# Attention and ternary feed-forward: one set of ternary weights with plain fp16 second pieces, and V products in two bursts of 256 queries

**Profiler page.** How to read it: one execution, slowest core, us unless ns; L and a number is a source line. 1 busy time by engine, 2 the same in 40 slices (tenths; PEclk the granted TensorE clock), 3 DMA queues, 4 the chain that set the end, 5 groups by cost and what they waited for, 6 DMA issues and landing times.

```text
span 866.5 us, 14132 instructions
## 1 busy us (share of the span) xinstructions
PE 795.6 (92%) x5068; PEld 248.9 (29%) x5068; DVE 761.0 (88%) x910; ACT 624.6 (72%) x1189; POOL 155.6 (18%) x231
## 2 busy tenths in 40 slices
PE   6548899999999999999999999999999999889886
PEld 3323422222222222222222222222222222235554
DVE  2557789999999999999999999999999997777777
ACT  3503468888888888888888888888888887754432
POOL 5311244430000000000000000000000340144443
PEclk9757769999999999999999999999999999999999
DMA  5423320111000000000000000000000000000001
GB/s 165 119 87 83 91 84 20 69 29 63 25 23 26 22 20 20 20 21 21 20 20 23 24 24 25 24 20 20 20 22 20 20 3 2 2 0 1 26 25 49
DMA packets 16877, 30.42 MB, mean 35 GB/s; under 512 B 4456, under 2 KB 12520, under 8 KB 16104
## 3 DMA queue, kind: packets, MB, share of 16 engines
q1 hardware_dynamic: 15688, 23.24, 8.2%
q10 hardware_dynamic: 1120, 6.29, 2.2%
HBM read 22.97 MB, written 5.77 MB: 33 GB/s over the span
## 4 chain that ended last, share of the span: by engine, by line
PE 75%; DVE 8%; ACT 6%; issue 5%; DMA 3%; SPq 1%; POOL 0%; ACTq 0%; POOLq 0%; DVEq 0%
PE ps L1047 29%; PE ps L1035 23%; PE ps L1001 10%; ACT prob L560 3%; PE ps L1149 3%; PE ps L1164 2%; PE ps L1068 2%; PE ps L974 2%; ACT acc_sb L549 2%; DVE mx L681 2%; DMA k_pieces<-pck 1%; DVE rest L805 1%; DVE rest L801 1%; DMA kop<-k_pieces 1%; DVE kop L761 1%
## 5 line engine op out<-in xcount | busy, mean ns | idle before, releaser
L681 DVE TENSOR_REDUCE mx<-ps 128x1 f32<-128x1024 f32 x512 | 603.7, 1220 | 33.4 <-PE ps L1001 27.2
L560 ACT ACTIVATE prob<-ps 128x512 f32<-128x512 f32 x1024 | 532.5, 605 | 107.7 <-PE ps L1035 107.5
L1035 PE MATMUL ps<-qop,kop 51*128 51x512 bf16 x1024 | 315.5, 386 | 8.8 <-ACT prob L560 5.2
L1047 PE MATMUL ps<-prob,vop 128*32 128x512 f32 x2048 | 273.4, 607 | 3.0
L1001 PE MATMUL ps<-kop,qop 48*128 48x512 f16 x1024 | 263.3, 393 | 13.5 <-DMA kop<-k_pieces 12.1
L1035 PEld LDWEIGHTS ps<-qop,kop 51*128 51x128 f16 x1024 | 77.9, 94 | 354.3 <-ACT prob L560 288.5
L398 POOL TENSOR_TENSOR mpc<-mx,zeros 128x16 bf16<-128x16 f32 x32 | 7.0, 220 | 535.0 <-DVE mx L681 535.0
L1001 PEld LDWEIGHTS ps<-kop,qop 48*128 48x128 bf16 x1024 | 51.6, 94 | 88.0 <-DVE mx L681 67.3
L1047 PEld LDWEIGHTS ps<-prob,vop 128*32 128x32 f32 x2048 | 40.7, 108 | 61.1 <-issue 42.8
L1149 PE MATMUL ps<-qop,upT 128*128 128x512 f16 x128 | 48.6, 379 | 9.4 <-DVE rest L801 9.3
L1149 PE MATMUL ps<-qop,upT_fine 128*128 128x512 f16 x128 | 48.5, 379 | 0.0
(11 more groups left out here) (107 smaller groups left out, 430.6 us busy)
## 6 DMA issues: line engine op xcount, KB each, us to landing
qop<-q_pieces SPq DMA_DIRECT2D x64, 192.0 KB
q_pieces<-pcs SPq DMA_DIRECT2D x16, 192.0 KB, 3.3
fraw<-in_L_ffn_W_up ACTq DMA_DIRECT2D x2, 1024.0 KB, 7.9
xr<-in_L_attn_x SPq DMA_DIRECT2D x4, 512.0 KB, 7.4
fraw<-in_L_ffn_W_gate ACTq DMA_DIRECT2D x2, 1024.0 KB, 5.0
fraw<-in_L_ffn_W_down ACTq DMA_DIRECT2D x2, 1024.0 KB, 7.5
kop<-k_pieces SPq DMA_DIRECT2D x8, 192.0 KB
out<-kop SPq DMA_DIRECT2D x3, 512.0 KB, 2.9
```

The costliest lines, as they stand in the source:

```text
L560: nc.scalar.activation(prob[:, t % PSLOTS, :], ps[:, 4 + slot_of(t) % 3, :], ACT.Exp, scale=SCALE).then_inc(prob_done, 1)
L681: v.tensor_reduce(mx[:, c % 2, p:p + 1], ps[:, 2 * (p % 2):2 * (p % 2) + 2, :], AX.XY, ALU.max, negate=True).then_inc(max_done, 1)
L1035: pe.matmul(ps[:, 4 + slot_of(t) % 3, :], kop[rows, b, HG * hg + j, key:key + P], qop[rows, c, j, :], start=True, stop=True).then_inc(scor ...
L1047: pe.matmul(ps[VW * j:VW * (j + 1), ACC, :], vop[:, b, key_tile(t), HG * hg + j, :], prob[:, t % PSLOTS, :], start=(group == 0), stop=(gro ...
```

**Old kernel.**

- time, median of 3 runs: 867.53 us (866.89 to 868.16)
- profiled execution: time, span: 868.3 us, 866.5 us
- TensorE busy (granted clock 1.00 from 160 to 840 us): 795.6 us, 92%
- VectorE busy: 761.0 us, 88%
- ScalarE busy: 624.6 us, 72%
- GpSimd busy: 155.6 us, 18%
- from 160 to 400 us: TensorE, VectorE, ScalarE busy: 236.77, 232.52, 203.50 us of 240
- from 780 to 820 us (feed-forward): TensorE, VectorE, ScalarE, GpSimd busy: 36.41, 30.65, 16.23, 17.88 us of 40

**Task.**

```python
q, k, v = x @ Wq.T, x @ Wk.T, x @ Wv.T            # heads of 8
scores = einsum('bsqhd,bthd->bqhst', qh, kh) / sqrt(8)
a_dot  = einsum('bqhst,bthd->bsqhd', softmax(scores), vh)
sigma  = elu(q)                                    # in groups of 64
a_mem  = sigma @ memory / (sigma @ memory_norm)
attn   = a_dot * (1 - w) + a_mem * w               # w = sigmoid(memory_weight)
x = layernorm(x + attn)

def ternary_quant(W):                              # -1, 0 or 1, times one scale
    scale = mean(abs(W)) + 1e-8
    return clip(round(W / scale), -1, 1) * scale
hidden = silu(x @ wu.T) * (x @ wg.T)               # wu, wg, wd: quantized weights
x = layernorm(x + hidden @ wd.T)
```

**Change tried.** Feed-forward part: the second copies of the weights, their scaling and GpSimd's scaling are gone. The first piece of the activations is now taken at 2048 times its value and that of the hidden values at half instead of 1/256, so that the plain difference is the second piece, in fp16, and meets the same weights. For activations VectorE makes it in one operation, for hidden values GpSimd does; VectorE's subtraction of hidden values is gone. The number of matmuls stays.

V products: a step's burst of four products over 512 queries becomes two bursts over 256 queries, one after the step's second score tile, one at its end. A tile counts as read after the second.

```diff
-FINE = 2.0 ** -11
-HID = 2.0 ** -8
+ZTOP = 2.0 ** 11
+HID = 2.0 ** -1
...
             def low_hidden(g, rs):
                 for rr in rs:
                     n = ER * g + rr
-                    pool.wait_ge(hrest_done, n + 1)
-                    pool.tensor_tensor(hp[:, g % 2, 1, rr, :], hid[n % 3][:, :], coarse[:, :].broadcast_to([P, HALF]), ALU.mult).then_inc(hlo_done, 1)
+                    pool.wait_ge(hhi_done, n + 1)
+                    pool.tensor_tensor(hp[:, g % 2, 1, rr, :], hid[n % 3][:, :], hp[:, g % 2, 0, rr, :], ALU.subtract).then_inc(hlo_done, 1)
...
-            def rest_pieces(g):
+            def low_pieces(g):
                 for kc in range(KC):
                     dve.wait_ge(zhi_done, KC * g + kc + 1)
-                    if g:
-                        dve.wait_ge(zp_done, KC * g)
-                    v.tensor_tensor(zc[:, kc, :], ps[:, zbank(g, kc), :], zp[:, g % 2, 0, kc, :], ALU.subtract).then_inc(zrest_done, 1)
+                    v.scalar_tensor_tensor(out=zp[:, g % 2, 1, kc, :], in0=ps[:, zbank(g, kc), :], scalar=ZTOP,
+                                           in1=zp[:, g % 2, 0, kc, :], op0=ALU.mult, op1=ALU.subtract).then_inc(zlo_done, 1)
...
             def make_hidden(n):
...
-                if n:
-                    dve.wait_ge(hhi_done, n)
-                    v.tensor_tensor(hid[(n - 1) % 3][:, :], hid[(n - 1) % 3][:, :], hp[:, (n - 1) // ER % 2, 0, (n - 1) % ER, :],
-                                    ALU.subtract).then_inc(hrest_done, 1)
...
-            def times_v(i, c, group):
+            def times_v(i, c, group, part):
 
                 q, b, hg = 4 * i + c, c // 2, c % 2
-                if group == 0:
+                cols = slice(HALF // 2 * part, HALF // 2 * (part + 1))
+                if group == 0 and part == 0:
                     if not is_first(i, c):
                         pe.wait_ge(acc_saved, q)
                 for j in range(HG):
                     t = tile_of(group, j)
-                    pe.wait_ge(prob_done, TILES * q + t + 1)
-                    pe.matmul(ps[VW * j:VW * (j + 1), ACC, :], vop[:, b, key_tile(t), HG * hg + j, :], prob[:, t % PSLOTS, :],
-                              start=(group == 0), stop=(group == TB - 1)).then_inc(pv_done, 1)
+                    if part == 0:
+                        pe.wait_ge(prob_done, TILES * q + t + 1)
+                    last = pe.matmul(ps[VW * j:VW * (j + 1), ACC, cols], vop[:, b, key_tile(t), HG * hg + j, :], prob[:, t % PSLOTS, cols],
+                                     start=(group == 0 and part == 0), stop=(group == TB - 1), skip_group_check=bool(part))
+                    if part:
+                        last.then_inc(pv_done, 1)
...
+            def burst(i, c, tb, part):
+
+                if tb > 1:
+                    times_v(i, c, tb - 2, part)
+                elif not is_first(i, c):
+                    times_v(*at(i, c, -1), TB - 2 + tb, part)
+
             def quad(i, c):
                 for tb in range(TB):
 
...
                     scores(i, c, HG * tb + 1)
+                    burst(i, c, tb, 0)
                     scores(i, c, HG * tb + 2)
...
-                    if tb > 1:
-                        times_v(i, c, tb - 2)
-                    elif not is_first(i, c):
-                        times_v(*at(i, c, -1), TB - 2 + tb)
+                    burst(i, c, tb, 1)
...
                 for r in rs:
                     n = ER * g + r
                     if r == 0:
-                        pe.wait_ge(zp_done, KC * (g + 1))
+                        pe.wait_ge(zlo_done, KC * (g + 1))
...
                         for kc in range(KC):
-                            for e, wt in ((0, upT), (1, upT_fine)):
-                                last = pe.matmul(ps[:, 2 * w + r % 2, :], wt[:, w, kc, P * r:P * (r + 1)], zp[:, g % 2, e, kc, :],
+                            for e in range(2):
+                                last = pe.matmul(ps[:, 2 * w + r % 2, :], upT[:, w, kc, P * r:P * (r + 1)], zp[:, g % 2, e, kc, :],
```

More of the change, by code:

```diff
@@ L60 @@
 ER = DE // P
-CONSTS = 6
+CONSTS = 5
 ONE_PAIR = (1.0 + 0x003C00 / 2 ** 23) * 2.0 ** -7
@@ L118, in attention_ffn_kernel @@
         upT = sb("upT", [P, 2, KC, DE], BF16)
-        upT_fine = sb("upT_fine", [P, 2, KC, DE], BF16)
         downT = kop[:, 0, 0:4, :].rearrange("p h s -> p (h s)").bitcast(BF16).rearrange("p (r d) -> p r d", r=ER)
-        downT_fine = kop[:, 0, 4:8, :].rearrange("p h s -> p (h s)").bitcast(BF16).rearrange("p (r d) -> p r d", r=ER)
         zp = qop[:, 0:2, :, :].rearrange("p c h s -> p (c h s)").bitcast(FP16).rearrange("p (b e k s) -> p b e k s", b=2, e=2, k=KC)
@@ L127, in attention_ffn_kernel @@
         hp = prob[:, :, :].rearrange("p t s -> p (t s)").bitcast(FP16).rearrange("p (b e r s) -> p b e r s", b=2, e=2, r=ER)
-        hscale = sb("hscale", [P, 4])
+        hscale = sb("hscale", [P, 5])
         silu = elu_e
@@ L135, in attention_ffn_kernel @@
         zeros = sb("zeros", [P, PAIRS])
-        coarse = sb("coarse", [P, 1])
-        zc = fraw[:, 0:KC * HALF].rearrange("p (k s) -> p k s", k=KC)
         ps = ctx.enter_context(nc.psum_tensor("ps", [P, 8, HALF], F32))
@@ L219, in attention_ffn_kernel @@
         f_in2, tern_step = sem("f_in2"), sem("tern_step")
-        tt_ready, tt_copied, fine_done = sem("tt_ready"), sem("tt_copied"), sem("fine_done")
+        tt_ready, tt_copied = sem("tt_ready"), sem("tt_copied")
         y_done, stat_done, var_done, rstd_done = sem("y_done"), sem("stat_done"), sem("var_done"), sem("rstd_done")
-        z_done, zt_ready, zhi_done, zrest_done, zp_done = sem("z_done"), sem("zt_ready"), sem("zhi_done"), sem("zrest_done"), sem("zp_done")
+        z_done, zt_ready, zhi_done, zlo_done = sem("z_done"), sem("zt_ready"), sem("zhi_done"), sem("zlo_done")
         up_ready, gate_ready, silu_done, hid_done = sem("up_ready"), sem("gate_ready"), sem("silu_done"), sem("hid_done")
-        hhi_done, hrest_done, hlo_done = sem("hhi_done"), sem("hrest_done"), sem("hlo_done")
+        hhi_done, hlo_done = sem("hhi_done"), sem("hlo_done")
         down_ready, y2_done, yout_done = sem("down_ready"), sem("y2_done"), sem("yout_done")
@@ L367, in _ @@
             pool.memset(zeros[:, :], 0.0).then_inc(const_ready, 1)
-            pool.memset(coarse[:, :], 1.0 / FINE).then_inc(const_ready, 1)
             def set_operands(b):
@@ L444, in rsqrt @@
                 pool.tensor_tensor(rstd[:, sts], rstd[:, sts], negexp[:, sts], ALU.pow).then_inc(rstd_done, 1)
[L446 to L449, removed]
             def low_hidden(g, rs):
@@ L453, in low_hidden @@
                     n = ER * g + rr
-                    pool.wait_ge(hrest_done, n + 1)
-                    pool.tensor_tensor(hp[:, g % 2, 1, rr, :], hid[n % 3][:, :], coarse[:, :].broadcast_to([P, HALF]), ALU.mult).then_inc(hlo_done, 1)
+                    pool.wait_ge(hhi_done, n + 1)
+                    pool.tensor_tensor(hp[:, g % 2, 1, rr, :], hid[n % 3][:, :], hp[:, g % 2, 0, rr, :], ALU.subtract).then_inc(hlo_done, 1)
             for g in range(3):
                 rsqrt(g)
-                if g == 1:
-                    low_pieces(0)
             for g in range(CHUNKS):
[L462 to L465, removed]
+                low_hidden(g, range(0, 5))
                 rsqrt(3 + g)
@@ L540, in high_pieces @@
                         act.wait_ge(gate_ready, ER * (g - 1))
-                    nc.scalar.activation(zp[:, g % 2, 0, kc, :], ps[:, zbank(g, kc), :], ACT.Copy).then_inc(zhi_done, 1)
+                    nc.scalar.activation(zp[:, g % 2, 0, kc, :], ps[:, zbank(g, kc), :], ACT.Copy, scale=ZTOP).then_inc(zhi_done, 1)
             def save_acc(i, c):
@@ L583, in _ @@
                     n = ER * g + r
+                    if n == 0:
+                        act.wait_ge(fscale_step, 8)
                     act.wait_ge(up_ready, n + 1)
@@ L587, in _ @@
                     nc.scalar.activation(silu[r % 2][:, :], ps[:, r % 2, :], ACT.Silu,
-                                         scale=wscale[:, 0, 0:1]).then_inc(silu_done, 1)
+                                         scale=hscale[:, 4:5]).then_inc(silu_done, 1)
                     if n:
@@ L730, in quad @@
                     copy_weights(4, 2)
-                    rest_pieces(0)
+                    low_pieces(0)
                     norm_attention(2)
@@ L738, in copy_weights @@
                     if k < 4:
-                        dst, fine = upT[:, k // 2, k % 2, :], upT_fine[:, k // 2, k % 2, :]
+                        dst = upT[:, k // 2, k % 2, :]
                     else:
-                        dst, fine = (t[:, 4 * (k - 4):4 * (k - 3), :].rearrange("p r d -> p (r d)") for t in (downT, downT_fine))
+                        dst = downT[:, 4 * (k - 4):4 * (k - 3), :].rearrange("p r d -> p (r d)")
                     v.tensor_copy(dst, ps[:, k % 4, :].bitcast(BF16)).then_inc(tt_copied, 1)
-                    dve.wait_ge(tt_copied, k + 1)
```

(55 more changed lines are left out.)

**Predicted.** The prediction took VectorE's maximum reductions to bound the attention loop, and VectorE and TensorE alternating to bound the feed-forward part. 867.5 + 2 (loop) - 4 (last two quads) - 12 (feed-forward) = 853.5 us, range 839 to 875 us.

**After the run.** Run time went down by 3.1%.

The changed kernel takes 840.58 us (median of 6 runs, 839.43 to 844.06) against 867.59 us: ratio 0.9691, 95% interval 0.9672 to 0.9711, so 27.0 us less.

The account below looks back on a forecast made before the run.

Parts of the forecast that it names:

- a loss of 2 us in the loop: Attention loop: two bursts bring no gain or a small loss of about 2 us.
- VectorE as the pace of the attention loop: Attention loop: twelve gapless maximum reductions, 1.19 us each, set the 2.39 us step; two bursts win at most 0.38 us a quad.
- ScalarE's 0.33 us wait behind the burst: Attention loop: ScalarE's 0.33 us wait behind the 1.06 us V burst in each step is mostly off the path.
- The price of a second burst: TensorE, attention loop: a second start-up of the four column groups and less overlap between neighbouring score products.
- strongest counter-case: Attention loop: draining and restarting the array costs 0.1 us a step over 240 steps, +24 us instead of +2, giving 875 us.
- The earlier wait for the saved accumulator: TensorE, one step a quad: this wait moves ahead of two score tiles and a maximum tile; no separate size given.
- The last two quads, -4 us: End of attention: no maxima left, ScalarE's wait is on the path, some 14 steps of 0.33 us, so -4 us.
- The feed-forward part, -12 us: Feed-forward part: VectorE and TensorE alternate on the chain; dropping VectorE's subtraction, 29.4 us in all, brings -12 us together.
- the first chunk, -7 us: Feed-forward, saved accumulator to first down product: 27 us with VectorE as limit; eight subtractions fewer are worth -7 us.
- The two chunks behind it: Feed-forward: two chunks of 24.4 us between down products fall towards TensorE's some 21.7 us, -2.5 us each.

**Why the prediction was right in its direction and wrong in its reason.**

The main cause of the 27.0 us is the V products in two bursts spread over the step: alone they took the kernel from 867.13 to 847.54 us. The prediction gave them a loss of 2 us in the loop and a gain of 4 us in the last two quads, and put most of the gain, 12 us, into the feed-forward part, which alone brought only 867.13 to 864.35 us. The measured 840.58 us lies inside the forecast range, 839 to 875 us around 853.5, but close to its lower end, and luck had a part in it: the bursts brought 17.6 us more than the forecast 2, and the some 9 us that were forecast too much for the feed-forward part made up for half of that.

**VectorE as the pace of the attention loop: wrong.** This is the step that failed. The prediction took twelve maximum reductions without a gap, 1.19 us each, as an engine at its limit, and so allowed two bursts at most 0.38 us a quad. With the reductions halved in the kernel before, VectorE idled for 1.10 us in a step and the loop stayed at 622.0 us. The records had no gap because a reduction's record is 1.22 us long while the next can start after 1.13 us; a wait of 0.06 us between two of them does not show as idle time. The trace of the kernel before held two signs of it (start us, length us): a pair of reductions in 2.35 us, which puts 1.13 us between their starts, and, in the last quads, after the reductions have ended, exponentials of two neighbouring steps that start 739.34 - 736.95 = 2.39 us apart, as in the loop.

```profile
51.53 2.35 DVE L681 TENSOR_REDUCE mx<-ps 128x1 f32<-128x1024 f32 x2 [9.02 <-PE ps L1001]
```

```profile
736.95 2.06 ACT L560 ACTIVATE prob<-ps 128x512 f32<-128x512 f32 x4 [0.33 <-PE ps L1035]
739.34 2.07 ACT L560 ACTIVATE prob<-ps 128x512 f32<-128x512 f32 x4 [0.33 <-PE ps L1035]
```

**ScalarE's 0.33 us wait behind the burst, called mostly off the path: it was on it.** The wait was one link of a closed ring over TensorE and ScalarE: burst 1.00 us, first score of the step to its exponential 0.42, from there to the fourth score, which needs the bank that this exponential frees, 0.65, and to the next burst 0.32, together the step's 2.39 us. No engine in it is full, since each waits for the next. TensorE's 236.77 busy us of 240, by modelled ends, do not contradict this: with two bursts it had 0.14 us more of them in a step (0.57 us each against 1.00) and needed 2.22 us. The Trainium skill has the general sign, in "Perfetto Trace Analysis", section Optimization Strategy: the same gap again and again, on the engine that should be saturated, can mean too little SBUF or PSUM for the next tile. The trace agrees in the gap, 0.33 us in step after step with three score banks, though ScalarE, busy for 203.50 of 240 us, was not taken for that engine; that more banks would close the gap was not tried. With both halves of the burst at the end of the step the ring was the same length and the time 867.77 us; with one half after the second score it was broken, a step fell to 2.22 us, a quad from 20.05 to 19.44 us, and 29 quads lost 17.9 us.

**The price of a second burst: real in kind, and paid.** The prediction's strongest counter-case was 0.1 us a step for the second burst's drain and restart, on top of 2.39 us. Two bursts of 0.57 us against one of 1.00 did cost 0.14 us a step; what the counter-case had wrong is the 2.39 us, which was the ring's length and not TensorE's own work, so that the step fell to 2.22 us all the same. The earlier wait for the saved accumulator, also foreseen, is 0.95 us once a quad on TensorE, and VectorE stands idle for 0.63 us a quad where it was two gaps of 0.2 us. It is counted in the 19.44 us.

**The last two quads, -4 us: about right.** They fell from 40.51 to 37.49 us, 3.0 us. Here the prediction put ScalarE's wait on the path, as it was in the whole loop.

**The feed-forward part, -12 us: three to four times too much.** From the last save to the end it went from 105.5 to 102.0 us. The mis-sized term is the first chunk, -7 us by its eight hidden subtractions. The prediction took VectorE as the limit of its 27 us. But half of the next chunk's up and gate products, 32 at 0.217 us, stand ahead of its down product, so that TensorE alone has 96 x 0.217 = 20.8 us there and about 1.5 us of turns. Only the rest was to be had: TensorE's waits for VectorE in this stretch (us in total, times, longest us), first of the kernel before, then after.

```profile
PE ps L1149 <- DVE rest L801: 4.6, 3, 1.9
```

```profile
PE ps L1137 <- DVE rest L784: 3.8, 4, 1.3
```

The stretch went from 27.1 us (save at 761.0, down product at 788.1) to 26.4 us (737.46, 763.8). The two chunks behind it gained 1.0 us each instead of 2.5. What held them shows in VectorE's timelines (start us, length us), first of the kernel before, in the first chunk:

```profile
781.87 2.09 DVE L761 TENSOR_SCALAR xr<-xr,mv,rstd 128x256 f32<-128x256 f32 x4
```

and of the kernel after, in the first and the second chunk, with GpSimd's in the second below:

```profile
755.88 3.75 DVE L746 TENSOR_SCALAR xr<-xr,mv,rstd 128x256 f32<-128x256 f32 x4
...
779.45 3.58 DVE L746 TENSOR_SCALAR kop<-xr,mv,rstd 128x256 f32<-128x256 f32 x4
782.95 1.40 DVE L784 SCALAR_TENSOR_TENSOR rest<-ps,hscale,elu_e 128x512 f32<-128x512 f32 x2
```

```profile
779.07 3.48 POOL L445 TENSOR_TENSOR prob<-rest,prob 128x512 f16<-128x512 f32 x3
```

L746 (L761 before) applies a normalization. Its four operations take 3.75 and 3.58 us instead of 2.09 (in the first chunk before, and again in the second, at 806.22 us), in the time in which GpSimd makes three low pieces in a row, where before it made one; the hidden values behind them come late, and TensorE waits 1.27 us. This was read from the traces and not tried by an experiment of its own. The Trainium skill, in "SBUF — State Buffer", section Who interferes with whom, says that such an operation of VectorE can need the pair of SBUF ports that GpSimd uses, and that whoever comes second then waits for the whole instruction. The trace agrees as far as it goes: single ones rise from 0.40 to 1.24 us beside GpSimd operations of 1.16 us.

**Left open.** By the medians the two halves of the change, each alone, save some 5 us less than both together; in the traced executions it is 4.3 + 22.2 against 27.0 us. No run shows where that gap comes from.

**What to carry to other kernels.**

A row of operations without idle time between them does not prove that their engine sets the pace: compare their spacing with the spacing of the same operation where work is certainly waiting. When no engine is full and one short gap returns every step, walk the ring of start times (who frees the bank, who fills it, what stands in the queue between) and add it up; if it gives the step, a long block in the in-order queue of one engine is worth splitting and spreading, even if its total grows. Before a stretch is called limited by one engine, count all that the other engine's queue holds in that stretch, work of the next stage included.

**What the runs showed of the hardware.**

Sixteen fp32 products of 256 columns in four column groups, issued back to back, held TensorE for 1.00 us, as eight of 512 columns did; a burst of eight of 256 columns with score products behind it holds it for 0.57 us, so that the split cost 0.14 us a step only where other products stood in between. A maximum over 1024 fp32 scores in PSUM has a record of 1.22 us, but the next can start 1.13 us after the start of it, so that a wait of 0.06 us between two of them left no gap in the records. A normalization of 128 x 256 fp32 values on VectorE took 0.40 us alone and up to 1.24 us beside GpSimd operations of 1.16 us.
